# A selective scan in which three of sixteen states go through no DMA transpose

**Profiler page.** One profiled execution on the slowest core, in us unless ns is written; L12 is line 12 of the kernel. 1 busy time (PEld: TensorE's weight loads), 2 busy tenths in 40 slices (PEclk: granted clock), 3 DMA queues, 4 the chain that ended last, 5 costly groups with the idle time before them and its releaser, 6 DMA issues.

```text
span 2720.7 us, 47541 instructions; the slowest of 8 cores (2699.0 to 2720.7 us)
## 1 busy us (share of the span) xinstructions
PE 1675.8 (62%) x16304; PEld 1248.0 (46%) x16304; DVE 1793.7 (66%) x1166; ACT 1615.1 (59%) x1603; POOL 1447.1 (53%) x750
## 2 busy tenths in 40 slices
PE   4613556566656655566656665666423569999993
PEld 1103555555555555555555555555312335555541
DVE  1297777777777777777767777777664545555534
ACT  2336677767777777677767776776245444444420
POOL 0088678777877787678767787777011201111110
PEclk9955666665656665555556565655756779999997
DMA  9838999999999999999999999999878545656659
GB/s 314 282 71 131 183 182 188 185 184 183 189 190 184 176 184 175 187 179 186 178 186 180 181 182 190 183 179 181 175 289 277 198 155 191 212 190 203 214 183 348
DMA packets 1178988, 532.63 MB, mean 196 GB/s; under 512 B 1153152, under 2 KB 1153280, under 8 KB 1161088
## 3 DMA queue, kind: packets, MB, share of 16 engines
q1 hardware_dynamic: 1162528, 401.65, 79.2%
q10 hardware_dynamic: 5472, 79.69, 8.2%
q0 software_dynamic: 10752, 48.24, 5.5%
HBM read 195.99 MB, written 56.62 MB: 93 GB/s over the span
## 4 chain that ended last, share of the span: by engine, by line
SPq 34%; PE 20%; DMA 14%; issue 10%; DVE 8%; ACT 6%; POOL 6%; ACTq 0%; DVEq 0%; POOLq 0%
SPq L264 17%; SPq L258 15%; PE ps_F L486 14%; POOL wr L999 5%; DMA hT<-hr 4%; DMA xld<-xT 4%; DMA ye<-yT_st 4%; DVE hr L806 2%; PE ps_T L469 2%; ACT Er L578 2%; ACT dAr L587 2%; PE ps_y L418 1%; DVE diagC L782 1%; DVE diagB L782 1%; DMA wT<-wr 1%
## 5 line engine op out<-in xcount | busy, mean ns | idle before, releaser
L806 DVE TENSOR_TENSOR_SCAN hr<-dAr,carry,ps_O 128x1024 bf16<-128x1024 bf16 x512 | 1177.9, 2334 | 252.9 <-PE ps_O L398 246.5
L999 POOL TENSOR_TENSOR wr<-Er,up 128x1024 bf16<-128x1024 bf16 x512 | 1122.8, 2203 | 415.7 <-ACT Er L578 407.9
L587 ACT ACTIVATE dAr<-dts,A_sb 128x1024 bf16<-128x1024 f32 x512 | 586.7, 1146 | 413.1 <-DVE hr L806 408.7
L418 PE MATMUL ps_y<-hT,diagC 128*128 128x128 bf16 x4096 | 458.4, 285 | 319.6 <-DMA hT<-hr 319.3
L578 ACT ACTIVATE Er<-dts,A_sb 128x1024 bf16<-128x1024 f32 x512 | 581.6, 1137 | 51.1 <-POOL wr L999 32.3
L418 PEld LDWEIGHTS ps_y<-hT,diagC 128*128 128x128 bf16 x4096 | 364.4, 129 | 345.7 <-issue 345.2
L398 PE MATMUL ps_O<-diagB,uT 128*128 128x128 bf16 x4096 | 471.1, 284 | 36.7 <-DVE hr L806 36.4
L486 PE MATMUL ps_F<-slab,xqT 128*128 128x512 bf16 x2048 | 457.4, 383 | 0.6 <-ACT slab L669 0.6
L398 PEld LDWEIGHTS ps_O<-diagB,uT 128*128 128x128 bf16 x4096 | 394.7, 133 | 76.5 <-issue 73.9
L384 PE MATMUL ps_c<-BT,wT 128*128 128x1 bf16 x4096 | 182.0, 166 | 390.7 <-DMA wT<-wr 389.2
L384 PEld LDWEIGHTS ps_c<-BT,wT 128*128 128x128 bf16 x4096 | 167.5, 106 | 443.3 <-issue 442.4
(11 more groups left out here) (84 smaller groups left out, 1378.9 us busy)
## 6 DMA issues: line engine op xcount, KB each, us to landing
Wn<-W ACTq DMA_DIRECT2D x30, 2048.0 KB, 9.6
xld<-xT SPq DMA_DIRECT2D x32, 1024.0 KB, 11.2
xt<-xT SPq DMA_DIRECT2D x32, 1024.0 KB, 6.4
slab<-x_own SPq DMA_DIRECT2D x8, 2048.0 KB, 13.4
d_st<-slab POOLq DMA_DIRECT2D x8, 2048.0 KB, 12.2
dch<-d_st POOLq DMA_DIRECT2D x64, 256.0 KB, 3.6
r_st<-dch POOLq DMA_DIRECT2D x56, 256.0 KB, 3.8
wT<-wr SPq DMA_TRANSPOSE x512, 3.3
```

What stands on the lines that cost most here:

```text
L418: mm = pe.matmul(ps_y[:, c * 128 : (c + 1) * 128], diagC[:, o : o + 128], hT[g % 6][:, c * 128 : (c + 1) * 128], start=False, stop=(n == N ...
L587: act.activation(dAr[g % 3][:], dts[i % 3][:, P:T], AF.Exp, scale=A_sb[:, g : g + 1]).then_inc(a_dA, 1)
L806: nc.vector.tensor_tensor_scan(hr[g % 6][:], dAr[g % 3][:], ps_O[g % 2][:], carry[:, o : o + 1], OP.mult, OP.add).then_inc(v_O, 1)
L999: g_.tensor_tensor(wr[p % 5][:], Er[p % 3][:], up[i % 2][:], OP.mult).then_inc(g_w, 1)
```

**Starting point.**

| what | before |
|---|---|
| time, median of 3 runs (lowest to highest) | 2717.68 us (2710.06 to 2779.19) |
| the profiled execution's own time | 2722.23 us |
| its span, on the slowest core | 2720.7 us |
| VectorE busy | 1793.7 us, 66% |
| TensorE busy | 1675.8 us, 62% |
| ScalarE busy | 1615.1 us, 59% |
| GpSimd busy | 1447.1 us, 53% |
| packets of the hardware DMA queue q1 | 79.2% of 16 engines' span |

**Task.**

```python
# x: (4, 2048, 4096), 16 states n per channel d
xp = einsum('bld,rd->blr', x, x_proj_w)
dt_in, B, C = xp[..., :128], xp[..., 128:144], xp[..., 144:160]
dt = softplus(einsum('blr,dr->bld', dt_in, dt_proj_w) + dt_proj_b)
h_t[d, n] = exp(dt_t[d] * A[d, n]) * h_(t-1)[d, n] + dt_t[d] * B_t[n] * x_t[d]
y_t[d]    = sum_n h_t[d, n] * C_t[n]  + D[d] * x_t[d]
x = layernorm(x + y)          # then the linear layer, residual, layer norm
```

**Patch.** States 4, 9 and 14 of every tile are handled without transposes of `wr` and `hr`. For these, TensorE makes u*B of the prefix in PSUM from a new transpose `upT` (one for each tile), VectorE multiplies `Er` with it and sums over the tokens in the same instruction, and after the scan GpSimd multiplies `hr` with a copy of C; TensorE adds that product into `ps_y` against the identity. The two PSUM buffers `ps_O` become `ps_I` and serve both kinds of input in the order `items`. `Er` gets a fourth buffer. The prefix products of the first 21 states are made by VectorE. The load of x is split into a prefix and an own half.

```diff
+        ZN = (4, 9, 14)
+        def is_z(k):
+            return k % N in ZN
+        def nz(k):
+            return 3 * (k // N) + sum(1 for z in ZN if z < k % N)
+        def nx(k):
+            return k - nz(k)
+        turned, n_h = [0] * 6, []
+        for k in range(G):
+            turned[k % 6] += not is_z(k)
+            n_h.append(turned[k % 6])
+        items, slot_items = [("P", p) for p in range(PL) if is_z(p)], {}
+        for k in range(G):
+            here = ([("P", k + PL)] if k + PL < G and is_z(k + PL) else []) + [("O", k)]
+            slot_items[k] = here
+            items += here
+        place = {it: k for k, it in enumerate(items)}
...
+            def load_xp(i):
+                if i >= 1:
+                    sp.wait_ge(g_up, i)
+                sp.dma_start(out=xp[:], in_=xT[i * 128 : (i + 1) * 128, 0:P]).then_inc(l_xp, 16)
+            def load_xo(i):
+                if i >= 1:
+                    sp.wait_ge(g_x, i)
+                sp.dma_start(out=xo[:], in_=xT[i * 128 : (i + 1) * 128, P:T]).then_inc(l_xo, 16)
...
+            def turn_up(i):
+                sp.wait_ge(g_up, i + 1)
+                if i >= 2:
+                    sp.wait_ge(p_P, 3 * (i - 1))
+                sp.dma_start(out=by_piece(upT[i % 2]), in_=up[i % 2][:], transpose=True).then_inc(l_up, 16)
             def turn_w(p):
-                sp.wait_ge(g_w, p + 1)
-                if p >= 5:
-                    sp.wait_ge(p_c, p - 4)
-                sp.dma_start(out=by_piece(wT[p % 5]), in_=wr[p % 5][:], transpose=True).then_inc(l_w[p % 5], 16)
+                k = nx(p)
+                if p < PL:
+                    sp.wait_ge(v_w, k + 1)
+                else:
+                    sp.wait_ge(g_w, k + 1 - nx(PL))
+                if k >= 5:
+                    sp.wait_ge(p_c, k - 4)
+                sp.dma_start(out=by_piece(wT[k % 5]), in_=wr[k % 5][:], transpose=True).then_inc(l_w[k % 5], 16)
...
+            load_xp(1)
+            turn_up(0)
             turn_u(0)
             for p in range(PL):
-                turn_w(p)
-            sp.wait_ge(g_x, 1)
-            sp.dma_start(out=xt[0][:], in_=xT[2 * 128 : 3 * 128, :]).then_inc(l_xt[0], 16)
+                if not is_z(p):
+                    turn_w(p)
+                if p == 8:
+                    turn_up(1)
+            load_xp(2)
+            load_xo(1)
             for g in range(G):
                 i, n = divmod(g, N)
-                if g + PL < G:
+                if g + PL < G and not is_z(g + PL):
                     turn_w(g + PL)
-                turn_h(g)
+                if not is_z(g):
+                    turn_h(g)
+                if n == 7 and i + 2 < NT:
+                    turn_up(i + 2)
                 if n == 6 and i >= 1:
                     store_y(i - 1)
                 if n == 8 and i + 1 < NT:
                     turn_u(i + 1)
-                if n == 9 and i + 3 < NT:
-                    sp.wait_ge(g_x, i + 2)
-                    sp.dma_start(out=xt[(i + 3) % 2][:],
-                                 in_=xT[(i + 3) * 128 : (i + 4) * 128, :]).then_inc(l_xt[(i + 3) % 2], 16)
+                if n == 6 and i + 3 < NT:
+                    load_xp(i + 3)
+                if n == 9 and i + 2 < NT:
+                    load_xo(i + 2)
...
+            def free_I(it):
+                k = place[it]
+                if k >= 2:
+                    kind, b = items[k - 2]
+                    if kind == "P":
+                        pe.wait_ge(v_P, nz(b) + 1)
+                    else:
+                        pe.wait_ge(v_O, b + 1)
+                return ps_I[k % 2]
+            def prefix_input(p):
+                i, n = divmod(p, N)
+                pe.wait_ge(l_up, 16 * (i + 1))
+                if i == 0:
+                    pe.wait_ge(v_dg, diag_at[("P", n)] + 1)
+                ps = free_I(("P", p))
+                for c in range(NC8):
+                    o = (n * NC8 + c) * 128
+                    mm = pe.matmul(ps[:, c * 128 : (c + 1) * 128], upT[i % 2][:, c * 128 : (c + 1) * 128],
+                                   diagC[:, o : o + 128], start=True, stop=True)
+                mm.then_inc(p_P, 1)
...
+                if is_z(g):
+                    pe.wait_ge(g_c, nz(g) + 1)
+                    for c in range(NC8):
+                        mm = pe.matmul(ps_y[:, c * 128 : (c + 1) * 128], gz[nz(g) % 2][:, c * 128 : (c + 1) * 128],
+                                       identb[:], start=False, stop=(n == N - 1 and c % 4 == 3))
+                    mm.then_inc(p_y, 1)
...
+                for it in slot_items.get(g + 1, []):
+                    fill(it)
...
+                if p >= 4:
+                    b = p - 4
+                    if is_z(b):
+                        act.wait_ge(v_P, nz(b) + 1)
+                    elif b < PL:
+                        act.wait_ge(v_w, nx(b) + 1)
+                    else:
+                        act.wait_ge(g_w, nx(b) + 1 - nx(PL))
+                act.activation(Er[p % 4][:], dtp[i % 2][:], AF.Exp,
                                scale=A_sb[:, p : p + 1]).then_inc(a_E, 1)
...
+            def weigh_first(p):
+                i, n = divmod(p, N)
+                k = nx(p)
+                v.wait_ge(a_E, p + 1)
+                if n == 0:
+                    v.wait_ge(g_up, i + 1)
+                if k >= 5:
+                    v.wait_ge(l_w[k % 5], 16 * (k // 5))
+                v.tensor_tensor(wr[k % 5][:], Er[p % 4][:], up[i % 2][:], OP.mult).then_inc(v_w, 1)
+            def last_state_z(p):
+                i, n = divmod(p, N)
+                o = (i % 2) * 3 + ZN.index(n)
+                v.wait_ge(a_E, p + 1)
+                v.wait_ge(p_P, nz(p) + 1)
+                if i >= 2:
+                    v.wait_ge(v_O, N * (i - 2) + n + 1)
+                nc.vector.scalar_tensor_tensor(Er[p % 4][:], Er[p % 4][:], 1.0, ps_I[place[("P", p)] % 2][:],
+                                               OP.mult, OP.mult, accum_out=carryZ[:, o : o + 1]).then_inc(v_P, 1)
...
+                if is_z(g):
+                    v.wait_ge(v_P, nz(g) + 1)
+                    o = (i % 2) * 3 + ZN.index(n)
+                    first = carryZ[:, o : o + 1]
+                else:
+                    if n == 0:
+                        v.wait_ge(v_c, i + 1)
+                    o = g % (2 * N)
+                    first = carry[:, o : o + 1]
+                nc.vector.tensor_tensor_scan(hr[g % 6][:], dAr[g % 3][:], ps_I[place[("O", g)] % 2][:], first,
                                              OP.mult, OP.add).then_inc(v_O, 1)
...
+            for it in diag_order[:3]:
+                diagonals(it)
             reverse_sum(0)
-            for n in range(12):
-                diagonals(n)
-            reverse_sum(1)
-            for n in range(12, N):
-                diagonals(n)
+            left = diag_order[3:]
+            for p in range(PL):
+                if is_z(p):
+                    last_state_z(p)
+                else:
+                    weigh_first(p)
+                if p == 11:
+                    reverse_sum(1)
+                diagonals(left.pop(0))
+            for it in left:
+                diagonals(it)
             diag_D(0)
             take_carry(0)
             for g in range(G):
                 i, n = divmod(g, N)
+                if g + PL < G and is_z(g + PL):
+                    last_state_z(g + PL)
                 scan(g)
...
+            def times_C(g):
+                z = nz(g)
+                if z == 0:
+                    g_.wait_ge(l_C, 16)
+                if z >= 2:
+                    g_.wait_ge(p_y, (z - 2) // 3 * N + ZN[(z - 2) % 3] + 1)
+                g_.wait_ge(v_O, g + 1)
+                o = (z % 3) * L
+                g_.tensor_tensor(gz[z % 2][:], hr[g % 6][:], Crep[:, o : o + L], OP.mult).then_inc(g_c, 1)
...
+                if g >= 1 and is_z(g - 1):
+                    times_C(g - 1)
+                if g + PL < G and not is_z(g + PL):
                     weigh(g + PL)
                 if n == 4 and i + 2 < NT:
```

More of the change, by code:

```diff
@@ L46, in _build @@
     out_hbm = nc.dram_tensor("out", [L, D], F32, kind="ExternalOutput").ap()
+    c_hbm = nc.dram_tensor("c_st", [3, L], BF16).ap()
     yT_hbm = nc.dram_tensor("yT_st", [L, D], BF16).ap()
@@ L61, in _build @@
         l_h = [sem(f"l_h{k}") for k in range(6)]
-        l_u = sem("l_u")
-        l_xt = [sem(f"l_xt{k}") for k in range(2)]
+        l_u, l_up = sem("l_u"), sem("l_up")
+        l_cst, l_C = sem("l_cst"), sem("l_C")
+        l_xp, l_xo = sem("l_xp"), sem("l_xo")
         l_yst = [sem(f"l_yst{k}") for k in range(2)]
@@ L73, in _build @@
         p_xproj, p_bt = sem("p_xproj"), sem("p_bt")
-        p_dtp, p_c, p_O, p_y = sem("p_dtp"), sem("p_c"), sem("p_O"), sem("p_y")
+        p_dtp, p_c, p_P, p_O, p_y = sem("p_dtp"), sem("p_c"), sem("p_P"), sem("p_O"), sem("p_y")
         p_T, p_F, p_w = sem("p_T"), sem("p_F"), sem("p_w")
@@ L77, in _build @@
```

(170 more changed lines are left out.)

8 lines of the change are left out of this document (4 added, 4 removed).

**Forecast.** The prediction took the transposes on SyncE's queue to bound the scan; 2 to 4 us a tile over 32 tiles, some 95 us, plus 10 us from the first products, gave about 2612 us, range 2540 to 2700 us.

**After the run.** Run time stayed within half a per cent, up by 0.46%.

The changed kernel takes 2727.85 us (median of 20 runs, 2714.45 to 2750.81) against 2716.34 us (20 runs) for the kernel before. The ratio is 1.0046, 95% interval 1.0026 to 1.0067: slower by about half a per cent, or 12 us. Runs in a slower state of the chip, such as three of the kernel before at 2764.89 to 2781.97 us, are in the medians but in no ratio of this document. The five transposes saved in each tile did not come off the end.

The account below looks back on a forecast made before the run.

Parts of the forecast that it names:

- the new wait: In the scan, VectorE waits before product-sums for `Er`, made behind the decay for g+2: about 6 to 7 us a tile.
- the sum in which it stands: In the scan, VectorE's 45 us of work plus about 6 to 7 us of waiting, giving 51 to 53 us a tile.
- the waits of VectorE for TensorE: In the scan, VectorE's idle time behind TensorE, which waits for transposed data; the forecast tile time included none of it.
- The transposes bound the kernel before: In the scan, 33 transposes a tile on SyncE's queue set the pace, 55.2 us a tile.
- five fewer bring the queue to 47 to 49 us a tile: In the scan, 28 transposes a tile instead of 33 save 6.3 to 8.4 us of the queue's time.
- VectorE's work rises to 45 us a tile: In the scan, 16 scans, a reverse sum, small work and three product-sums of about 1.3 us each make 45 us.
- So a tile takes 51 to 53 us instead of 55.2 us, and 95 us come off: In the scan, 2 to 4 us saved a tile over 32 tiles, some 95 us off the end.
- The first products on VectorE give 10 us: Before the scan, VectorE's quicker first products, with no GpSimd in the way, save another 10 us.
- The way to a slower kernel: In the scan, TensorE's two shared PSUM buffers stretch three slots: 57 us a tile, about 2775 us; slower by over 2%, chance 0.10.

**Why the prediction was wrong, though it foresaw the new wait.**

The forecast was 2612 us, a gain of about 4%; the kernel became 0.46% slower (2727.85 against 2716.34 us, ratio 1.0046). The main cause is a wait that the change built in: VectorE stands 221.6 us in all before 96 product-sums (the instruction that multiplies `Er` with the prefix input and sums over the tokens), because it takes each one ahead of a scan whose own inputs come earlier, and ScalarE makes the `Er` for it (the decay of the prefix tokens) only behind the decay for a scan two states ahead. With the product-sum put behind that scan, TensorE's filling of the two PSUM buffers turned to match, and work, transposes and buffers as they were, the wait fell to 55.8 us and the ratio to the kernel before from 1.0046 to 0.9515. With `Er` put ahead of the decay on ScalarE instead, and nothing else turned, the wait fell to 83.6 us and the ratio to 0.9725.

The prediction foresaw this wait, and at nearly its size. What failed is the sum in which it stands: the waits of VectorE for TensorE were put at nothing, and they still took 4.2 us of a tile.

The parts of a tile on VectorE, from busy time and waits from 400 to 1600 us, divided by the tiles in that time (scans/16):

| us a tile | before, core 0 | after, core 0 | product-sum behind the scan, core 4 |
|---|---|---|---|
| scans in 1200 us (a number, no time) | 356 | 348 | 383 |
| VectorE busy | 40.5 | 43.5 | 44.9 |
| wait for Er | none | 7.3 | 1.9 |
| waits for TensorE (scan input, carry) | 13.1 | 4.2 | 3.0 |
| tile | 53.9 | 55.2 | 50.1 |

Point by point:

- *The transposes bound the kernel before, and five fewer bring the queue to 47 to 49 us a tile.* Right, and near in size: after, the queue was held for 46 us of a tile, and stood idle for the rest.
- *VectorE's work rises to 45 us a tile.* Near: 43.5 us; one product-sum took 1.22 us where 1.3 us were put.
- *A new wait of 6 to 7 us a tile, for Er behind the decay, more in slot 4, nothing in slot 9.* Near, and right in kind: 7.3 us a tile; from 400 to 1600 us 4.2 us on average in slot 4 (the slot of state 4), 2.5 us in slot 15, 0.6 us in slot 9.
- *So a tile takes 51 to 53 us instead of 55.2 us, and 95 us come off.* This step failed, at both ends of the subtraction. The 51 to 53 us were VectorE's work and the new wait alone (45 + 6 to 7, so 51 to 52), as if the old waits for TensorE went to nothing once the queue was no longer the bound. They fell from 13.1 to 4.2 us, and 3.0 us are there even with the new wait mostly gone; what keeps them there stays open. And the 55.2 us came from the core of the profile's page, the slowest, between 1000 and 1600 us; on seven of eight cores a tile took 53.9 us. With the measured parts the same sum gives 43.5 + 7.3 + 4.2 = 55.0 us against 53.9 us: a tile that is 1.1 us longer, where 2 to 4 us less were forecast.
- *The first products on VectorE give 10 us.* Mis-sized: the first scan came 23 us earlier (200.5 against 223.7 us). With no special states, so that only these first products, the split load of x and the fourth `Er` buffer are left of the change, the kernel took 2685.98 us, a ratio of 0.9934, at the old pace of a tile.
- *The way to a slower kernel was put down to two PSUM buffers for two kinds of input.* Not as it was put: the scans' wait for their input fell from 164.5 to 56.4 us in 1200 us, and with the product-sum behind the scan the kernel is fast with the same two buffers. But the two buffers pass a late product-sum on: TensorE's filling for the scans stood 216.7 of the 1200 us before product-sums that held a buffer, and 33.1 us with the product-sum behind the scan.

With most of the wait out of the way the three special states are worth about 4%: 2567.77 us with the product-sum behind the scan, against 2685.98 us with no special states. Below about 50 us a tile the kernel does not go with these orders: with the product-sum behind the scan and `Er` ahead of the decay as well, it took 2574.2 us, no better, as VectorE's waits for TensorE grew from 72.5 to 118.4 us in 1200 us. What sets those 50 us stays open.

The Trainium skill, "Perfetto Trace Analysis", section "Optimization Strategy", says that a gap repeated for a stretch on an engine can mean too few buffers. Here the gap repeated in every tile from 400 to 1600 us, about 4.2 and 2.5 us, but no buffer was added to close most of it: the order of instructions did it. Whether a third PSUM buffer would have done it too was not tried.

**What to carry to other kernels.**

When a bound is lifted, add up the engine that comes next with its waits, old and new, and take the pace before from a typical core, not from the slowest one that the page shows. An instruction moved onto an in-order engine brings the lateness of its input to everything behind it: ask what its producer does just before, and put it behind work that is ready, not in front of it. A wait that was foreseen and sized is a thing to remove before the change is judged. Here that took one order turned round, and the ratio went from 1.0046 to 0.9515.

**What the runs showed of the hardware that was not expected.**

The early start of the scan is more than work moved away from GpSimd. Before, the VectorE instructions that make the diagonals of B and C took 3.13 us each next to GpSimd's products, and 1.21 us from the first that began after the last of GpSimd's had ended (193.61 + 3.09 = 196.7 us); after, with GpSimd idle, the same instruction took 1.22 us, and the prefix product that took GpSimd 2.1 us at its median, and 3.09 us beside the diagonals, took VectorE 0.68 us. Before, slowest core, then after (start, duration, engine, line, operation):

```profile
182.43 3.13 DVE L782 TENSOR_TENSOR diagB<-identb_sb,BT 128x1024 bf16<-128x1024 bf16 x1
185.48 3.13 DVE L782 TENSOR_TENSOR diagC<-identb_sb,BT 128x1024 bf16<-128x1024 bf16 x1
...
193.61 3.09 POOL L999 TENSOR_TENSOR wr<-Er,up 128x1024 bf16<-128x1024 bf16 x1
...
197.70 1.21 DVE L782 TENSOR_TENSOR diagC<-identb_sb,BT 128x1024 bf16<-128x1024 bf16 x1
```

```profile
181.56 1.22 DVE L916 TENSOR_TENSOR diagC<-identb_sb,BT 128x1024 bf16<-128x1024 bf16 x1
182.69 0.68 DVE L928 TENSOR_TENSOR wr<-Er,up 128x1024 bf16<-128x1024 bf16 x1
183.29 1.22 DVE L916 TENSOR_TENSOR diagB<-identb_sb,BT 128x1024 bf16<-128x1024 bf16 x1
```

The Trainium skill, "SBUF — State Buffer", section "Who interferes with whom", says that a VectorE instruction with two inputs in SBUF contends with a GpSimd instruction that reads SBUF. These rows agree, at 3.13 against 1.21 us. The reverse sum, also with two SBUF inputs, fits it: 2.3 us at its shortest, 3.2 us at its median before and 3.9 us after. The scans, whose second stream comes from PSUM, kept their 2.3 us throughout.
